# Moving the copies of the turned rests from VectorE to ScalarE in the second attention

## The chip, the cores and the metric

The kernel runs on one core of a Trainium2 chip. A core has TensorE (PE, matrix products and transposes), VectorE (DVE), ScalarE (ACT), GpSimd (POOL) and SyncE (SP, which issues transfers). Each takes its instructions in order from its own queue; they meet only at semaphores, which one raises and another waits for. The metric is the device time of one execution in microseconds (us), median of several runs.

## The reference

Two layers run over x, 4 batches of 512 tokens with 128 values. Each layer adds a cross-attention to a context of 154 tokens and then a mixture of experts, both on the layer norm of x (weights, masks and biases left out here):

```
x = x + L0_xattn(layernorm(x), ctx)       # 16 heads of 64
x = x + L0_ffn(layernorm(x))              # 16 experts, 8 chosen, and a shared one
x = x + L1_xattn(layernorm(x), ctx)       # 16 heads of 8
x = x + L1_ffn(layernorm(x))              # 8 experts

# L1_xattn, for each batch and head:
scores = q @ k.T / sqrt(8)                # 512 x 154
attn   = softmax(scores)
out    = attn @ v                         # 512 x 8 for each head, 128 for all
h      = relu(out @ W1 + b1);  result = h @ W2 + b2
```

The change touches L1_xattn alone, the second attention.

## The kernel before, in words

The second attention runs over four batches (`b`), and in each over four groups (`g`) of four heads (`i`): 16 slots a batch. Batch 0 and batch 3 are written out, batches 1 and 2 are a loop (`chunks`). The queues are pipelined by hand: all five functions below follow the same order of slots, and each keeps its own place in it.

In slot (g, i) TensorE issues the scores of the next head (`score`, L1912), four products of 128 tokens by 154 keys. VectorE finds the negative maximum of each row (`scan`, L1767), ScalarE takes the exponential with that bias and sums the rows (L1688, four instructions a slot, one for each 128 tokens `t`), VectorE takes the reciprocal (L1772), and GpSimd multiplies (`norm_head`, L1561 and L1562).

The probabilities then have to be turned, so that keys lie on partitions. A row has 154 of them: 128 go through the array as one tile for each head, and the 26 left of all four heads are collected in a tile of their own, the rests. So a group has five turns, heads 0 to 3 and the rests (`turn_head`, L1925), each four transposes into one of two PSUM banks (`turn`, alternating). One group behind the scores, TensorE turns head i in slot i, and in the last slot head 3 and then the rests. Each turned bank is copied to SBUF (`turn_out`, L1778): heads into `probs1_t`, rests into `probs1_rt`. VectorE makes all five copies, each in the slot behind its transposes; the last two, head 3 and rests, so fall into the first slot of the next group, behind that slot's scan and reciprocal. At the end of a batch they come before the scan of the next one, since the batch's function ends with what is still due.

In the first slot of each group TensorE issues `mix` for the group turned last: eight matmuls of L1935 over `probs1_t` and then two of L1937 over `probs1_rt` (an instruction of the source can be two of the trace), which add up in the bank `acc1`. It waits until all five copies of that group are out:

```
pe.wait_ge(turned1_out, 20 * b + (5 * g + 5))
```

`turned1` counts turned banks, `turned1_out` counts copies. Behind `mix` TensorE turns head 0 of the next group, and then does what else the slot holds (`layer1_slots`): products for the next batch's queries (Q0 to Q3) and keys (K0, K1), values (V, VR), the feed-forward of the batch before (W1a, W1b, W2), its layer norm turned (XN), the router's product (LT) and its turning (LTT). ScalarE and VectorE take such results out one slot later (`use`): on ScalarE between the second and third exponential of a slot, on VectorE behind the copies. `keys_hi` (L1666) rounds keys on ScalarE at the end of slot (0, 3), where there is a next batch but one. `mix_out` (L1670) takes `acc1` out on ScalarE when a batch is complete, in slot (1, 0) of the next.

Behind the four batches each engine finishes what is due (in `main`) and goes on with the second mixture of experts; ScalarE's first work there is to round four weight tiles (L2171).

Of the kernel before, what the change touches and what calls it, by code (L numbers as in the profile page):

```python
# [26 lines left out]
ACT = mybir.ActivationFunctionType  # L27
# [8 lines left out]
BATCH, SEQ = 4, 512  # L36
# [14 lines left out]
GROUPS = 4  # L51
GH = HEADS // GROUPS
# [86 lines left out]
def layer1_slots(post, nxt):  # L139

    return {
        (0, 0): ["Q3"], (0, 1): ["K0"] * nxt, (0, 2): ["K1"] * nxt, (0, 3): [],
        (1, 0): ["V", "VR"], (1, 1): ["W1a"] * post, (1, 2): ["W1b"] * post, (1, 3): ["W2"] * post,
        (2, 0): [], (2, 1): [], (2, 2): ["XN"] * post, (2, 3): ["LT"] * post,
        (3, 0): ["Q0"] * nxt, (3, 1): ["Q1"] * nxt, (3, 2): ["Q2"] * nxt, (3, 3): ["LTT"] * post,
    }
# [11 lines left out]
def program(nc, a, out):  # L161
    stack = ExitStack()

    def sem(name):
        return stack.enter_context(nc.semaphore(name))

    def sb(where, name, shape, dtype=F32):
        return where.enter_context(nc.sbuf_tensor(name, shape, dtype))

    with stack:  # L170
# [97 lines left out]
        with ExitStack() as l1:  # L268
# [9 lines left out]
            probs1_t = sb(l1, "probs1_t", [P, GH, SEQ])  # L278
            probs1_rt = sb(l1, "probs1_rt", [P, SEQ])
# [32 lines left out]
        turn = [psum[:, 4 + n, :] for n in range(2)]  # L312
# [93 lines left out]
        turned1 = sem("turned1")  # L406
        turned1_out = sem("turned1_out")
# [39 lines left out]
        def chunks(eng, body):  # L447

            body(0, 0, 1)
            with eng.Fori(1, BATCH - 1) as b:  # L450
                body(b, 1, 1)
            body(BATCH - 1, 1, 0)
# [6 lines left out]
        def row(x, b):  # L459

            return x[:, bass.ds(b, 1), :].rearrange("p a n -> p (a n)")
# [23 lines left out]
        def settled(eng):  # L485

            eng.wait_ge(x_loaded, 16)
# [1023 lines left out]
        def uses1_before(b):  # L1511

            if isinstance(b, int) and b == 0:
                return n_first
            if isinstance(b, int) and b == BATCH:
                return n_first + n_one + n_each * (BATCH - 2) + n_last
            return (b - 1) * n_each + (n_first + n_one)
# [102 lines left out]
        def attention1_scalar(act):  # L1620
            def weights():
                act.wait_ge(l1_loaded, L1_LOADS)
                nc.scalar.activation(wq1[0][:], wq1_raw, ACT.Copy).then_inc(wq1_hi, 1)
                nc.scalar.activation(gate1[0][:], gate1_raw, ACT.Copy).then_inc(wq1_hi, 1)

            def use(event, b, uses, before):

                n, kind = uses[event], event[0]
                held = first1[n - 1] if uses is FIRST_USES1 else work1
                if event in ("W2", "LT", "LTT"):  # L1630
                    return
                if event == "XN":
                    settled(act)
                act.wait_ge(work1_ready, before + n)
                if kind == "Q":
                    i = int(event[1])
                    nc.scalar.activation(q1[:, i, :], held, ACT.Identity, bias=bq_col[:, i:i + 1]).then_inc(split1_hi, 1)
                elif kind == "K":
                    half = int(event[1])
                    for q in range(2 * half, 2 * half + 2):  # L1640
                        last = nc.scalar.activation(kf[:, q, :], held[:, CTX * (q % 2):CTX * (q % 2) + CTX], ACT.Identity,
                                                    bias=bk_col[:, q:q + 1], scale=DH1 ** -0.5)
                    last.then_inc(work1_free, 1)
                elif event == "V":
                    nc.scalar.activation(v1_main[:].rearrange("p (i g s) -> p i g s", i=QUADS, g=GROUPS)[:, :, :, 0:DH1],
                                         held[:, 0:D].rearrange("p (i g d) -> p i g d", i=QUADS, g=GROUPS), ACT.Copy)\
                        .then_inc(work1_free, 1)
                elif event == "VR":
                    for i in range(QUADS):
                        rows = slice(RPAD * i, RPAD * i + RPAD)  # L1650

                        step = V1_STEP + DH1
                        last = nc.scalar.activation(
                            v1_rem[rows, RPAD * i:RPAD * i + step * GROUPS].rearrange("p (g s) -> p g s", s=step)[:, :, 0:DH1],
                            held[rows, RPAD * i:RPAD * i + RPAD].rearrange("p (g d) -> p g d", g=GROUPS), ACT.Copy)
                    last.then_inc(work1_free, 1)
                elif event in ("W1a", "W1b"):
                    k = int(event == "W1b")
                    nc.scalar.activation(hid_t[:, k, :], held, ACT.Relu, bias=b1_col[:, k:k + 1]).then_inc(work1_free, 1)
                elif event == "XN":  # L1660
                    nc.scalar.activation(row(xt_b[0], b - 1), held, ACT.Copy).then_inc(split1_hi, 1)

            def keys_hi(written):

                act.wait_ge(work1_free, written)
                nc.scalar.activation(khi[:], kf[:], ACT.Copy, scale=lo_rows).then_inc(khi_ready, 1)  # L1666

            def mix_out(b):
                act.wait_ge(mixed1, b + 1)
                nc.scalar.activation(att_t, acc1, ACT.Identity, bias=bv_col).then_inc(mixed1_out, 1)  # L1670

            def first(kind):
                act.wait_ge(bk_scaled, 1)
                for event in LAYER1_FIRST:
                    if event[0] == kind:
                        use(event, 0, FIRST_USES1, 0)
                if kind == "K":
                    keys_hi(FIRST_USES1["K1"])

            def body(b, post, nxt):  # L1680
                slots, uses, before = layer1_slots(post, nxt), USES1[post, nxt], uses1_before(b)
                waiting = []
                for g in range(GROUPS):
                    for i in range(GH):
                        for t in range(NT):
                            if t % 2 == 0:
                                act.wait_ge(scores1_scanned, 32 * b + (8 * g + 2 * i + t // 2 + 1))
                            last = nc.scalar.activation(probs1[g % 2][:, i, t, :], scores[i % 2][:, t, 0:CTX], ACT.Exp,  # L1688
                                                        bias=neg_max[g % 2][:, i, t:t + 1],
                                                        accum_out=den[g % 2][:, i, t:t + 1])  # L1690
                            if t % 2:
                                last.then_inc(probs1_ready, 1)
                            if t == 1:

                                for event in waiting:
                                    use(event, b, uses, before)
                        waiting = slots[g, i]
                        if nxt and (g, i) == (0, 3):
                            keys_hi(before + uses["K1"])
                        if post and (g, i) == (1, 0):  # L1700
                            mix_out(b - 1)
                        if not post:
                            if (g, i) == (1, 0):
                                act.wait_ge(l1_const, 4)
                            xa_ends[0]((g, i))
                for event in waiting:
                    use(event, b, uses, before)

            xa_ends = []

            def main(xa_end):
                xa_ends.append(xa_end)
                chunks(act, body)

            def end(event):
                if event == "mix":
                    mix_out(BATCH - 1)
                else:
                    use(event, BATCH, END_USES1, uses1_before(BATCH))
            return weights, first, main, end  # L1720

        def attention1_vector(dve):
# [49 lines left out]
                nc.vector.reciprocal(rden[g % 2][:, i, :], den[g % 2][:, i, :]).then_inc(recip1_ready, 1)  # L1772

            def turn_out(b, g, i):
                u = 5 * (g % 4) + i
                dve.wait_ge(turned1, 20 * b + (5 * g + i + 1))
                dst = probs1_t[:, i, :] if i < GH else probs1_rt[:]
                nc.vector.tensor_copy(dst, turn[u % 2]).then_inc(turned1_out, 1)  # L1778

            def first():  # L1780
                for event in LAYER1_FIRST:
# [746 lines left out]
```

## Time and profile before

| | |
|---|---|
| Median of 3 runs | 868.33 us (867.69 to 868.69) |
| Profiled execution | 867.03 us, of which the span is 865.2 us |
| Second attention | about 448 to 641 us of the span |
| TensorE, share of the span busy | 90%, mean granted clock 0.944 |
| VectorE, ScalarE, GpSimd | 69%, 62%, 53% |

The span is the time from the first to the last instruction that the profile has; the execution's time has what lies around it too. Times in the views are us from the span's start. A granted clock of 1.00 is TensorE's full speed, 2.4 GHz, and 0.50 is 1.2 GHz; a value between them is a mean over a stretch that has both.

### The profile page before, as it was taken

How to read it: one execution, taken by the hardware profiler on the slowest of the kernel's cores; microseconds unless marked ns; L12 is line 12 of the kernel's file. 1: busy time of each engine (PE TensorE's matmuls, PEld its weight loads, DVE VectorE, ACT ScalarE, POOL GpSimd, SP SyncE). 2: the span in 40 equal slices, each digit the busy share in tenths (PEclk: the TensorE clock that was granted, in tenths of full speed). 3: DMA queues.
4: the chain of work that ended last, by engine and by line, in shares of the span. 5: the costliest groups of instructions: out<-in, count | busy, mean ns of one | idle time of the engine just before them, and what ended most of it. 6: DMA issues, size and time to landing. Idle time of an engine off the chain costs nothing.

```text
span 865.2 us, 14024 instructions
## 1 busy us (share of the span) xinstructions
PE 778.0 (90%) x4169; PEld 579.0 (67%) x4169; DVE 599.3 (69%) x1444; ACT 537.3 (62%) x1656; POOL 454.2 (53%) x556
## 2 busy tenths in 40 slices
PE   8899998998998988999988787887877999999997
PEld 7776675676665766777766565565645777668785
DVE  2567757767573875777856777677747996788785
ACT  1357646645652664555557675757647787768785
POOL 0345453543443874766677675655535444465464
PEclk8879999999999999999995998989899999899999
DMA  9400000300000333323510000000000002222120
GB/s 221 177 1 2 1 1 1 100 1 1 4 1 1 100 98 113 122 97 119 210 60 0 1 2 0 1 0 1 1 1 1 0 1 76 67 67 75 58 76 26
DMA packets 18781, 40.75 MB, mean 47 GB/s; under 512 B 2656, under 2 KB 9056, under 8 KB 18336
## 3 DMA queue, kind: packets, MB, share of 16 engines
q1 hardware_dynamic: 16688, 36.81, 13.2%
q10 hardware_dynamic: 2032, 3.20, 1.5%
q8 instruction: 29, 0.48, 0.2%
q14 instruction: 32, 0.26, 0.1%
HBM read 38.76 MB, written 1.25 MB: 46 GB/s over the span
## 4 chain that ended last, share of the span: by engine, by line
PE 50%; DVE 15%; POOL 13%; issue 12%; ACT 7%; DMA 1%; POOLq 0%; SPq 0%; DVEq 0%; ACTq 0%
POOL h_lo L1401 6%; PE psum L496 6%; PE psum L498 5%; PE psum L497 5%; PE psum L1036 4%; PE psum L1073 3%; PE psum L2105 3%; POOL probs L1562 3%; PE psum L2107 3%; PE psum L2106 3%; PE psum L1052 2%; PE psum L1126 2%; PE psum L1044 2%; ACT probs L1688 2%; PE psum L1925 1%
## 5 line engine op out<-in xcount | busy, mean ns | idle before, releaser
L1688 ACT ACTIVATE probs<-psum,neg_max 128x154 f32<-128x154 f32 x256 | 97.0, 405 | 42.2 <-DVE neg_max L1767 42.1
L1401 POOL TENSOR_TENSOR h_lo<-h,h_hi 128x512 fp32r<-128x512 f32 x68 | 87.8, 1292 | 49.8 <-ACT h_hi L1344 49.6
L673 ACT ACTIVATE probs<-psum,neg_max 128x150 f32<-128x150 f32 x256 | 95.0, 393 | 25.0 <-DVE neg_max L794 25.0
L2245 POOL TENSOR_TENSOR h_lo<-h,h_hi 128x512 fp32r<-128x512 f32 x40 | 54.1, 1352 | 58.1 <-ACT h_hi L2194 57.9
L546 POOL TENSOR_TENSOR rests<-probs,rden 128x88 f32<-128x88 f32 x64 | 21.5, 335 | 100.1 <-DVE rden L822 99.9
L2342 DVE TENSOR_TENSOR h<-psum,shares 128x512 f32<-128x512 f32 x80 | 53.9, 685 | 20.1 <-ACT psum L2184 19.0
L1562 POOL TENSOR_TENSOR probs<-probs,rden 128x512 f32<-128x512 f32 x64 | 66.7, 1042 | 0.0
L548 POOL TENSOR_TENSOR probs<-probs,rden 128x512 f32<-128x512 f32 x64 | 66.7, 1042 | 0.0
L828 DVE COPY probs_t<-psum 128x512 f32<-128x512 f32 x64 | 43.4, 677 | 29.8 <-PE psum L1126 29.8
L1366 ACT ACTIVATE psum<-psum 128x512 f32<-128x512 f32 x64 | 37.2, 582 | 41.5 <-PE psum L498 41.0
L1469 DVE TENSOR_TENSOR gated<-psum,shares 128x512 f32<-128x512 f32 x64 | 44.0, 688 | 24.0 <-ACT psum L1366 23.8
L1767 DVE TENSOR_REDUCE neg_max<-psum 128x2 f32<-128x308 f32 x128 | 54.9, 471 | 7.1 <-PE psum L1912 6.7
L794 DVE TENSOR_REDUCE neg_max<-psum 128x2 f32<-128x300 f32 x128 | 54.4, 463 | 7.7 <-PE psum L498 6.4
L2184 ACT ACTIVATE psum<-psum,b_cols 128x512 f32<-128x512 f32 x80 | 52.5, 658 | 11.5 <-PE psum L498 10.3
L1561 POOL TENSOR_TENSOR rests<-probs,rden 128x104 f32<-128x104 f32 x64 | 23.1, 362 | 69.3 <-DVE rden L1772 68.9
L496 PE MATMUL psum<-xt_bhi,w_both 128*128 (+1 forms) x136 | 56.3, 414 | 3.2 <-DVE h L1474 1.8
L1912 PE MATMUL psum<-keys,q 128*128 128x154 f32 (+1 forms) x256 | 51.3, 323 | 8.2 <-ACT probs L1688 6.2
L1344 ACT ACTIVATE h_hi<-h 128x512 fp32r<-128x512 f32 x68 | 42.6, 626 | 25.9 <-DVE h L1474 22.6
L2194 ACT ACTIVATE h_hi<-h 128x512 fp32r<-128x512 f32 x80 | 49.9, 625 | 11.3 <-DVE h L2342 10.9
L2105 PE MATMUL psum<-h_hi,w2s_hi 128*128 128x512 f32 x128 | 54.1, 423 | 3.0 <-POOL h_lo L2245 2.0
L1688 ACT ACTIVATION_READ_ACCUMULATOR probs<-psum,neg_max 128x1 f32 x256 | 56.6, 221 | 0.0
L1778 DVE COPY probs_t<-psum 128x512 f32<-128x512 f32 x64 | 43.0, 676 | 19.2 <-PE psum L1925 18.9
(262 smaller groups left out, 2341.4 us busy)
## 6 DMA issues: line engine op xcount, KB each, us to landing
shares<-share_dram SPq DMA_DIRECT2D x32, 512.0 KB, 3.7
shares<-share_dram SPq DMA_DIRECT2D x20, 256.0 KB, 3.4
raw<-in_w SPq DMA_DIRECT2D x2, 2048.0 KB, 11.2
raw<-in_w SPq DMA_DIRECT2D x1, 3264.0 KB, 13.0
share_first<-share_dram SPq DMA_DIRECT2D x8, 256.0 KB, 3.4
x_tok<-in_x SPq DMA_DIRECT2D x4, 256.0 KB, 14.7
act<-share_dram SPq DMA_DIRECT2D x4, 256.0 KB, 3.6
out<-x_tok SPq DMA_DIRECT2D x4, 256.0 KB, 3.1
```

Of the source, the lines that this page charges most:

```text
L496: nc.tensor.matmul(dst, w[0], x[0], start=True, stop=False)
L548: nc.gpsimd.tensor_tensor(rows[:, :, 0:MAIN], rows[:, :, 0:MAIN], r.to_broadcast([P, NT, MAIN]), ALU.mult)\
L673: last = nc.scalar.activation(probs[g % 2][:, head, t, :], scores0[t][:, h, :], ACT.Exp, bias=neg_max[g % 2][:, head, t:t + 1], accum_out= ...
L794: nc.vector.tensor_reduce(neg_max[g % 2][:, pair, t], scores0[t], AX.X, ALU.max, negate=True)\
L1401: nc.gpsimd.tensor_tensor(h0_lo[e % SPLITS][:], h0[e % 2][:], h0_hi[e % SPLITS][:].bitcast(F32), ALU.subtract)\
L1562: nc.gpsimd.tensor_tensor(rows[:, :, 0:MAIN], rows[:, :, 0:MAIN], r.to_broadcast([P, NT, MAIN]), ALU.mult)\
L1688: last = nc.scalar.activation(probs1[g % 2][:, i, t, :], scores[i % 2][:, t, 0:CTX], ACT.Exp, bias=neg_max[g % 2][:, i, t:t + 1], accum_ou ...
L1767: nc.vector.tensor_reduce(neg_max[g % 2][:, i, t], scores[i % 2][:, t, 0:CTX], AX.X, ALU.max, negate=True)\
L2105: nc.tensor.matmul(dst, w[0], h, start=start, stop=False)
L2184: nc.scalar.activation(dst, up1[u % 4], ACT.Gelu_apprx_tanh, bias=b1_cols[:, u:u + 1]).then_inc(gelu_done, 1)
L2245: engine.tensor_tensor(h1_lo[u % 4][:], src[u % 4][:], h1_hi[u % 4][:].bitcast(F32), ALU.subtract)\
L2342: nc.vector.tensor_tensor(h1[u % 4][:], act1_held[u % 2], shares1[:, e % RING1, :], ALU.mult).then_inc(h1_done, 1)
```

## The change

VectorE no longer copies the rests: `turn_out` returns for i == GH (4). A new function of ScalarE, `rest_out`, does it with an ACTIVATE Copy. It stands in the first slot of a group, between the second and third exponential, and so one slot after the transposes in TensorE's order: in slot (g, 0) the rests of group g - 2 (for g below 2 these belong to the batch before). The last two copies stand behind all slots, before ScalarE goes on to the second mixture. So that the counter `turned1_out` keeps its meaning, `rest_out` waits for the four copies of heads before it, and VectorE's copy of head 0 waits for the copy of the rests before it.

```
+            def rest_out(b, g):
+
+                u = 5 * (g % 4) + GH
+                act.wait_ge(turned1, 20 * b + (5 * g + GH + 1))
+                act.wait_ge(turned1_out, 20 * b + (5 * g + GH))
+                nc.scalar.activation(probs1_rt[:], turn[u % 2], ACT.Copy).then_inc(turned1_out, 1)
...
                             if t == 1:
 
+                                if i == 0 and not (isinstance(b, int) and b == 0 and g < 2):
+                                    rest_out(b, g - 2)
                                 for event in waiting:
                                     use(event, b, uses, before)
...
                 chunks(act, body)
+                rest_out(BATCH - 1, GROUPS - 2)
+                rest_out(BATCH - 1, GROUPS - 1)
...
             def turn_out(b, g, i):
+                if i == GH:
+                    return
                 u = 5 * (g % 4) + i
                 dve.wait_ge(turned1, 20 * b + (5 * g + i + 1))
-                dst = probs1_t[:, i, :] if i < GH else probs1_rt[:]
-                nc.vector.tensor_copy(dst, turn[u % 2]).then_inc(turned1_out, 1)
+                if i == 0 and not (isinstance(b, int) and b == 0 and g == 0):
+                    dve.wait_ge(turned1_out, 20 * b + 5 * g)
+                nc.vector.tensor_copy(probs1_t[:, i, :], turn[u % 2]).then_inc(turned1_out, 1)
```

## Rows read from the trace of the kernel before

**Rows 1.** The page, part 1: busy us, share of the span, instructions.

```profile
PE 778.0 (90%) x4169; PEld 579.0 (67%) x4169; DVE 599.3 (69%) x1444; ACT 537.3 (62%) x1656; POOL 454.2 (53%) x556
```

**Rows 2.** Busy us by stretch: PE, PEld, DVE, ACT, POOL, clock, DMA.

```profile
464.00:641.00 177.00, 144.96 (x892) 101.08 (x891) 127.05 (x323) 115.84 (x533) 108.10 (x147) 0.92 0.00 1
...
571.00:578.00 7.00, 6.30 (x27) 5.21 (x31) 6.47 (x17) 5.16 (x25) 4.10 (x6) 0.51 0.00 0
```

**Rows 3.** Waits, 455 to 640 us: us in total, times, longest.

```profile
DVE probs_t L1778 <- PE psum L1925: 18.9, 13, 2.5
...
PE psum L1935 <- DVE probs_rt L1778: 6.1, 8, 1.0
```

**Rows 4.** Timeline, fourth group of batch 0: start, us, instruction, [idle before <- releaser].

```profile
479.99 0.66 DVE L1778 COPY probs_t<-psum 128x512 f32<-128x512 f32 x1
...
480.57 0.68 DVE L1778 COPY probs_rt<-psum 128x512 f32<-128x512 f32 x1
...
481.31 1.06 PE L1935 MATMUL psum<-probs_t,v_main 128*32 128x512 f32 x8 [0.95 <-DVE probs_rt L1778]
```

**Rows 5.** Timeline, start of batch 1.

```profile
492.25 0.68 DVE L1778 COPY probs_rt<-psum 128x512 f32<-128x512 f32 x1
492.85 0.85 DVE L1767 TENSOR_REDUCE neg_max<-psum 128x2 f32<-128x308 f32 x2
...
492.98 1.06 PE L1935 MATMUL psum<-probs_t,v_main 128*32 128x512 f32 x8 [0.66 <-DVE probs_rt L1778]
493.35 0.39 ACT L1688 ACTIVATE probs<-psum,neg_max 128x154 f32<-128x154 f32 x1 [1.79 <-DVE neg_max L1767]
...
493.73 0.38 ACT L1688 ACTIVATE probs<-psum,neg_max 128x154 f32<-128x154 f32 x1
...
496.28 0.69 ACT L1637 ACTIVATE q<-psum,cols 128x512 fp32r<-128x512 f32 x1 [0.59 <-PE psum L498]
```

**Rows 6.** ScalarE by line: count, busy us, mean ns, idle before.

```profile
L637 ACT ACTIVATE mixed_t<-psum 128x512 f32<-128x512 f32 x32 | 17.4, 594 | 42.6 <-PE psum L1044 42.6
```

**Rows 7.** Timeline, start of batches 2 and 3.

```profile
540.85 1.20 PE L1912 MATMUL psum<-keys,q 128*128 x8 [0.32 <-issue]
...
541.34 0.86 DVE L1767 TENSOR_REDUCE neg_max<-psum 128x2 f32<-128x308 f32 x2
...
541.98 1.06 PE L1935 MATMUL psum<-probs_t,v_main 128*32 128x512 f32 x8
...
588.71 1.10 PE L1912 MATMUL psum<-keys,q 128*128 128x154 f32 x8
...
589.74 1.06 PE L1935 MATMUL psum<-probs_t,v_main 128*32 128x512 f32 x8
```

**Rows 8.** Timeline, second group of batch 1.

```profile
503.39 0.46 ACT L1688 ACTIVATE probs<-psum,neg_max 128x154 f32<-128x154 f32 x1
...
503.97 1.06 PE L1935 MATMUL psum<-probs_t,v_main 128*32 128x512 f32 x8 [0.97 <-DVE probs_rt L1778]
```

**Rows 9.** Timeline, third and fourth group of batch 1.

```profile
514.20 0.69 DVE L1778 COPY probs_t<-psum 128x512 f32<-128x512 f32 x1
...
515.86 0.64 PE L1935 MATMUL psum<-probs_t,v_main 128*32 128x512 f32 x4
...
527.36 0.66 DVE L1778 COPY probs_t<-psum 128x512 f32<-128x512 f32 x1
...
529.08 1.08 PE L1935 MATMUL psum<-probs_t,v_main 128*32 128x512 f32 x4
```

**Rows 10.** Timeline, the end of the second attention.

```profile
631.72 1.18 ACT L2171 ACTIVATE w1s_hi<-raw 128x512 fp32r<-128x512 f32 x2
...
638.20 0.69 DVE L1778 COPY probs_rt<-psum 128x512 f32<-128x512 f32 x1 [0.15 <-PE psum L1925]
...
641.11 0.69 ACT L1670 ACTIVATE xn_in<-psum,cols 128x512 f32<-128x512 f32 x1 [7.17 <-PE psum L1937]
```

**Rows 11.** Timeline, the layer norm of batch 1 turned, in batch 2.

```profile
571.53 1.11 PE L1890 MATMUL psum<-ident,xn_out 128*128 128x128 f32 x4 [1.57 <-DVE xn_out L717]
```

## The prediction

> **What bounds the kernel now.** I read the page first, then the busy time of the stretch that changes, then its waits, then the timeline at every place where rests are copied. The page says that TensorE is busy nine tenths of the span [rows 1], but that is an average over four stages. In the second attention, from 464 to 641 us, TensorE is busy 145 of 177 us, VectorE 127, ScalarE 116 and GpSimd 108 [rows 2]: nobody is full, so the stretch is a round of waits and what counts is who is late at each hand-over. The hand-over in question: `mix` (eight matmuls of L1935, two of L1937) starts only when the copy of the rests has landed. The waits put 6.1 us in 8 cases on exactly that [rows 3], and the timeline at a plain group start shows it: VectorE copies head 3 at 479.99 and the rests at 480.57, this ends at 481.25, and `mix`, which had stood idle for 0.95 us, starts at 481.31 [rows 4]. So wherever the rests land later than `mix` would else start, the whole round moves, because after `mix` TensorE goes on in order with the next transposes, and ScalarE and VectorE wait for what these release: ScalarE's q at 496.28 waited for TensorE's L498 [rows 5].
>
> **What the change removes and adds.** 16 copies of 0.68 us leave VectorE [rows 4]; 16 Copies come onto ScalarE, each behind the second of four exponentials of a slot, each with two waits. ScalarE's own plain copy of the same shape from PSUM takes 0.594 us [rows 6]; I take that; the nearest others bound it at 0.58 and 0.69 (q in [rows 5], with a bias column). A landed copy starts the next engine 0.06 us later (481.25 to 481.31, [rows 4]); I use 0.06 for VectorE to ScalarE too. The copy of the rests still may not start before head 3's is done, so the two copies stay in series: only the engine of the second changes. What VectorE gains is 0.60 us at a group start (480.57 less 479.99 is the pitch of such a copy). VectorE gets one wait more, ahead of head 0 of the next group; that copy needs transposes that TensorE issues behind `mix`, and `mix` waits for the same event, so this wait never ends last.
>
> **(a) Start of batches 1, 2, 3: three copies.** Here VectorE copies the rests at the end of the batch, before it scans the new scores. In the new order ScalarE copies them behind two exponentials of the new batch, which need that scan. Batch 1: the copy now starts at 492.25, the scan at 492.85, the exponentials at 493.35 and 493.73, `mix` at 492.98 [rows 5]. Afterwards the scan moves up into the place of the copy, 492.25; the first exponential comes 0.50 later as now, 492.75; two at 0.38 (493.35 to 493.73) are through at 493.51; the copy takes 0.59, and 0.06 more brings `mix` to 494.16, against 492.98: 1.18 us late. Batch 2: the scan can't move up, because the scores that it reads are only started at 540.85; it stays near 541.34 (I take 541.30), so `mix` comes at 541.30 + 0.50 + 0.76 + 0.59 + 0.06 = 543.21, against 541.98: 1.23. Batch 3: the scores start at 588.71; with the same 0.45 the scan is at 589.16 and `mix` at 591.07, against 589.74: 1.33 [rows 7]. In batches 2 and 3 `mix` doesn't wait for the rests at all now (no idle time before it), so this is a wait where there was none. Sum 3.74 us. Bounds: 0 each if the round behind has slack that takes it up, and 1.5 each if the scan gains nothing anywhere. I take the full sum, as the next steps (`mix`, transposes, q on ScalarE, q on VectorE, scan) each wait for the one before.
>
> **(b) Second group of batches 1, 2, 3 (the rests of the batch before): three copies.** In batches 1 and 2 ScalarE is behind there, since it has just rounded the keys: its second exponential starts at 503.39 and is through at 503.77, and the copy and 0.06 give 504.42, against `mix` at 503.97: 0.45 late [rows 8]. Batch 2 has the same pattern 49 us later: 0.45. Batch 3 rounds no keys and is a plain place: head 3's copy ends, 0.06, 0.59, 0.06, against VectorE's back-to-back pitch: 0.05. Sum 0.95.
>
> **(c) Third and fourth group of batches 1 to 3: six copies.** In the third group TensorE has W2 and scores to do ahead of `mix`: head 3's copy ends at 514.89, so the rests land at 515.54, and `mix` starts at 515.86 for reasons of its own; the slack is 0.26. In the fourth (the router's product stands ahead) it is 528.02, 528.67 and 529.08; the slack is 0.35 [rows 9]. Cost 0. The 0.6 us that VectorE wins here buys nothing: next it waits for TensorE's W2 or scores. ScalarE's last two exponentials come about 1 us later, under `mix`, whose first eight matmuls alone run 1.06 us [rows 4]. If that cover failed, the reciprocals, and with them GpSimd and the turns, would be late by the 0.4 us that 1 us has over the 0.60 won, at each of the 11 group starts inside the batches.
>
> **(d) Batch 0 and the end: four copies.** At 480.57 it is 479.99 + 0.66 + 0.06 + 0.59 + 0.06 = 481.36 against 481.31: 0.05 [rows 4]. The other three start when TensorE's transposes of the rests end, as at 638.20 [rows 10]; there ScalarE's 0.59 against 0.69 gains 0.1 each, 0.3. The last one has a price to watch: ScalarE now rounds four weights of the mixture from 631.72 on, in its idle time, and will be held until the last rests are turned. It would round them from 638.8 on; two run 1.18, so four end at 641.2 at the latest, and its next duty, copying the result of `mix`, comes at 641.11 [rows 10]. I cost it at 0; if they don't overlap, it is 0.1.
>
> **Sum.** 3.74 + 0.95 + 0.05 - 0.3 = 4.4 us more. The profiled execution took 867.03 us, 865.2 of it the span; it would take 871.4. It lies 1.3 us under the median of the runs, 868.33, which the change takes to 872.7.
>
> **Rivals.** *TensorE's clock falls after the new gaps.* The trace has such places: after 1.57 us without work at 571.53 the granted clock is 0.51 from 571 to 578, about 1.2 in place of 2.4 GHz, and there TensorE is busy 6.30 us [rows 2, 11]. At full clock that work would be at most half, 3.1 us, less; some stands beside other engines' work, so I take 2. Batch 1's gap grows to 0.66 + 1.18 = 1.8 us, batches 2 and 3 get 1.2 and 1.3. One fall: 874.7; three: 878.7. For it: 1.8 is over 1.57. Against: TensorE is busy on both sides of it. The Trainium skill warns of just this (TensorE: Matmul & The Clock Gate, "HAM oscillation — how this bites in real kernels"): idle gaps between bursts of matmuls throttle the engine, and the next burst starts cold. The trace agrees at 571 us; by that rule each new gap that is long enough makes the change dearer still.
> *The same, with the other sign.* There are three such stretches, each behind the turning of a layer norm (from 523, 571 and 619 us). What stands around these gaps shifts by up to 4 us, and the trace doesn't show how near they are to not slowing TensorE at all; without one or two of them it is 870.7 or 868.7.
> *The delay is taken up.* If (a) is absorbed by later waits, 0.7 us is left and the time is 869.0. Against it: the chain of (a).
> *VectorE was the bound.* If at the 11 group starts inside the batches the next scan sets the pace, each gains 0.60 us, 6.6 in all; less the 3.7 of (a) this is 865.4. It decides as soon as TensorE is ready for the transposes behind `mix` before VectorE is. For it: 127 us busy. Against: VectorE waits 18.9 us, in 13 cases, for just these transposes [rows 3].
>
> **How the numbers follow.** The forecast, 871.0 to 874.2, has 0.55; a fall of the clock 0.17; a slow stretch less 0.13; delay taken up 0.09; VectorE the bound 0.06. About 0.2%, 1.7 us, is what can be told from no change. Slower by more than this: 0.55 + 0.17 + 0.08 of the fewer slow stretches = 0.80. Within: 0.05 + 0.09 = 0.14. Faster: 0.06. The range 868.3 to 877.5 leaves out VectorE as the bound, several falls of the clock and half of the delay taken up.
>
> **What would show it.** Right: `mix` at the three batch starts has ScalarE's copy as its releaser, and some 1.2 us later behind the scores; at the second group of batches 1 and 2 0.4 later; at groups three and four no idle time before `mix`; the end of the stretch 4 us later and everything behind it as before. Wrong: a stage at the batch start as long as now; rounding of weights that ends after 641 plus the shift; a different number of slow stretches between 464 and 641; VectorE's waits for the transposes behind `mix` getting shorter instead of longer.

## The result, and the profile after

| | before | after |
|---|---|---|
| Median of 5 runs | 868.33 us (865.20 to 868.69) | 874.18 us (870.55 to 875.58) |
| Ratio, 95% interval | | 1.009 (1.0062 to 1.0117) |
| Profiled execution / its span | 867.03 / 865.2 us | 870.55 / 868.5 us |
| Second attention, from the `mix` of batch 0's fourth group to the last `mix` | 157.64 us | 165.41 us |

The change makes the kernel slower, by more than was forecast: 872.7 over 868.33 is 1.0050, under the interval, although 874.18 lies in the range. The two medians are 5.9 us apart, a quotient of 1.0067 that lies inside the interval; by the ratio it is 7.8 us, 5.4 to 10.2.

The two profiled executions can't simply be subtracted. That of after is the fastest of its five runs, and it reached the stretch early, with the same code ahead of it: the `mix` of batch 0's fourth group starts at 477.45 against 481.31 [rows 4], 3.86 us earlier. The last `mix` starts at 642.86 against 638.95, 3.91 us later, so the stretch between them grew by 7.8 us while the span grew by 3.3. Profiles are compared below inside this part, called "the stretch".

The page's first part, the kernel after (engine, busy us, share of the span, instructions):

```profile
PE 778.1 (90%) x4169; PEld 576.8 (66%) x4169; DVE 590.8 (68%) x1428; ACT 545.6 (63%) x1672; POOL 453.8 (52%) x556
```

Against [rows 1] TensorE's work is the same, VectorE has 16 instructions and 8.5 us less, ScalarE 16 and 8.3 us more. The work moved as it should; the time went into waits. The waits of the second attention, after (455 to 643 us: us in total, times, longest):

```profile
DVE probs_t L1792 <- PE psum L1939: 26.3, 13, 3.3
...
PE psum L1949 <- ACT probs_rt L1673: 10.4, 9, 1.8
```

`mix` waits 10.4 us for ScalarE's copy where it waited 6.1 for VectorE's, and VectorE, relieved, waits 26.3 us in place of 18.9 for the transposes behind `mix` [rows 3]. The timeline shows where (start, us, instruction, idle before and its releaser): start of batch 1, its second, third and fourth group, starts of batches 2 and 3, and the end.

```profile
488.38 0.85 DVE L1778 TENSOR_REDUCE neg_max<-psum 128x2 f32<-128x308 f32 x2
...
488.88 0.39 ACT L1695 ACTIVATE probs<-psum,neg_max 128x154 f32<-128x154 f32 x1 [1.19 <-DVE neg_max L1778]
...
489.26 0.38 ACT L1695 ACTIVATE probs<-psum,neg_max 128x154 f32<-128x154 f32 x1
...
489.63 0.59 ACT L1673 ACTIVATE probs_rt<-psum 128x512 f32<-128x512 f32 x1
...
490.27 0.64 PE L1949 MATMUL psum<-probs_t,v_main 128*32 128x512 f32 x4 [1.80 <-ACT probs_rt L1673]
...
501.03 0.68 ACT L1673 ACTIVATE probs_rt<-psum 128x512 f32<-128x512 f32 x1
...
501.75 0.64 PE L1949 MATMUL psum<-probs_t,v_main 128*32 128x512 f32 x4 [1.47 <-ACT probs_rt L1673]
...
513.47 0.60 ACT L1673 ACTIVATE probs_rt<-psum 128x512 f32<-128x512 f32 x1
...
514.41 0.64 PE L1949 MATMUL psum<-probs_t,v_main 128*32 128x512 f32 x4
...
526.51 0.60 ACT L1673 ACTIVATE probs_rt<-psum 128x512 f32<-128x512 f32 x1 [0.20 <-DVE probs_t L1792]
...
527.24 0.64 PE L1949 MATMUL psum<-probs_t,v_main 128*32 128x512 f32 x4
...
540.94 1.08 PE L1949 MATMUL psum<-probs_t,v_main 128*32 128x512 f32 x4 [1.19 <-ACT probs_rt L1673]
...
594.11 0.64 PE L1949 MATMUL psum<-probs_t,v_main 128*32 128x512 f32 x4 [1.39 <-ACT probs_rt L1673]
...
642.21 0.60 ACT L1673 ACTIVATE probs_rt<-psum 128x512 f32<-128x512 f32 x1 [5.53 <-PE psum L1939]
...
642.70 1.14 ACT L2185 ACTIVATE w1s_hi<-raw 128x512 fp32r<-128x512 f32 x2
643.74 1.14 ACT L2185 ACTIVATE w2s_hi<-raw 128x512 fp32r<-128x512 f32 x2
645.02 0.69 ACT L1677 ACTIVATE xn_in<-psum,cols 128x512 f32<-128x512 f32 x1
```

At the start of batch 1 the chain reads off line by line: scan, first exponential 0.50 us later, second 0.38 later, copy, and 0.05 us after the copy has ended `mix`, after 1.80 us without work where there were 0.66 [rows 5]. In the third and fourth group `mix` has no idle time before it, as before [rows 9].

How long each part of the stretch takes, from one `mix` to the next, shows what else is there. Busy time by stretch, after (PE, PEld, DVE, ACT, POOL, granted clock of TensorE, DMA share): batch 0's fourth group, the first and second group of batch 1, then the 4 us behind the two `mix` at 501.75 and 540.94.

```profile
477.45:490.27 12.82, 9.07 (x55) 6.28 (x55) 8.80 (x20) 8.58 (x37) 5.73 (x9) 1.00 0.00 1
490.27:501.75 11.48, 8.61 (x57) 6.19 (x57) 7.14 (x17) 9.02 (x40) 6.68 (x11) 1.00 0.01 1
501.75:514.41 12.66, 12.04 (x76) 8.20 (x77) 5.82 (x15) 9.69 (x44) 9.24 (x12) 0.87 0.00 1
503.00:507.00 4.00, 3.60 (x19) 1.97 (x18) 0.69 (x1) 1.76 (x7) 2.37 (x3) 0.58 0.00 0
...
540.50:544.00 3.50, 3.06 (x10) 0.89 (x11) 0.53 (x2) 1.86 (x9) 2.71 (x5) 0.51 0.00 0
```

The kernel before in the part that answers to the third of these lines:

```profile
503.97:515.86 11.89, 10.64 (x76) 7.52 (x76) 7.13 (x18) 9.53 (x44) 9.74 (x13) 1.00 0.01 1
```

The first two parts are longer by the copy's delay alone: 12.82 against 11.67 (481.31 to 492.98), 11.48 against 10.99 (492.98 to 503.97), both at full clock. The third has a `mix` that nothing delays at its end, and still takes 12.66 in place of 11.89: just behind the gap of 1.47 us TensorE's granted clock is 0.58, that is mostly 1.2 GHz, and it is busy 12.04 us for work that took 10.64. After has three such slow places that before lacks, behind `mix` at 501.75, 540.94 and 553.82. They cost 0.8, 1.4 and 1.5 us: 12.66 less 11.89; 12.88 (540.94 to 553.82) less 10.99 and less 0.5 for the late copy at its end; 13.40 (553.82 to 567.22) less 11.88. The three slow places behind the layer norms are there in both kernels, but in after they lie elsewhere in the round and the first is shorter: from 523 to 530 us the granted clock is 0.76, in before 0.52. Two parts beside them, those that start at 514.41 and 629.16, take 0.4 and 0.6 us less than before, and the 7.8 us hold that too.

### The profile page after: what moved, and what is told of

Read it like the earlier page. It is cut to its first block, busy times and chain, and to the rows that moved or that the text cites. A ratio compares the mean times of both kernels' runs of the same rounds, so it can differ in the third digit from the quotient of the medians.

```text
span 868.5 us, 14055 instructions
## 1 busy us (share of the span) xinstructions
PE 778.1 (90%) x4169; PEld 576.8 (66%) x4169; DVE 590.8 (68%) x1428; ACT 545.6 (63%) x1672; POOL 453.8 (52%) x556
## 3 DMA queue, kind: packets, MB, share of 16 engines
HBM read 38.76 MB, written 1.25 MB: 46 GB/s over the span
## 4 chain that ended last, share of the span: by engine, by line
PE 48%; DVE 15%; POOL 14%; issue 13%; ACT 8%; DMA 1%; POOLq 0%; SPq 0%; DVEq 0%; ACTq 0%
POOL h_lo L1401 7%; PE psum L496 6%; PE psum L498 5%; PE psum L497 5%; PE psum L1036 4%; PE psum L1073 3%; PE psum L2119 3%; POOL probs L1562 3%; PE psum L2121 3%; PE psum L2120 3%; PE psum L1126 2%; PE psum L1052 2%; PE psum L1044 2%; ACT probs L1695 2%; PE psum L1939 1%
## 5 line engine op out<-in xcount | busy, mean ns | idle before, releaser
L1792 DVE COPY probs_t<-psum 128x512 f32<-128x512 f32 x64 | 43.1, 677 | 26.6 <-PE psum L1939 26.3
L2198 ACT ACTIVATE psum<-psum,b_cols 128x512 f32<-128x512 f32 x80 | 52.6, 658 | 11.8 <-PE psum L498 10.4
```

The lines of the kernel that those rows point to most:

```text
L2198: nc.scalar.activation(dst, up1[u % 4], ACT.Gelu_apprx_tanh, bias=b1_cols[:, u:u + 1]).then_inc(gelu_done, 1)
```

## The experiments

Each ratio is against the kernel before, run on the same chip. "In the stretch" compares one profiled execution of each kernel, from `mix` to `mix` as above, so it has no interval.

### Which of the copies cost?

Four kernels carry a part of the change. In the condition at the call of `rest_out` only the groups named remain; the others stay on VectorE (the copies at the end too, in all but the two runs that say so). `turn_out` has the matching condition.

```
-                                if i == 0 and not (isinstance(b, int) and b == 0 and g < 2):
+                                if i == 0 and g in PART and not (isinstance(b, int) and b == 0 and g < 2):
                                     rest_out(b, g - 2)
# batch starts put back on VectorE:  PART = (1, 2, 3), end on ScalarE
# batch starts only:                 PART = (0,)
# second groups only:                PART = (1,)
# third and fourth groups, end:      PART = (2, 3), end on ScalarE
```

Batch starts put back. 

> Theory 1, the landing: the change costs what `mix` waits longer, 3.7 us at the three batch starts and 0.9 us at the second groups, and on top of it stretches of slow TensorE clock behind the gaps that grew. Here VectorE copies the rests at the three batch starts again, ScalarE the other 13. Then 0.95 + 0.05 - 0.3 = 0.7 us are left and fewer slow stretches: 868.5 to 870.5. Theory 2, the engine: ScalarE's added work costs wherever it stands, 5.85 / 16 = 0.37 us a copy. Then 13 copies cost 4.8 us: about 873.

Measured: 1.0034 (1.0015 to 1.0054), 869.91 against 866.48 us; in the stretch +4.6. That is more than the 0.7 us of the late landings left: the slow places behind the second groups of batches 1 and 2 are still there, and these parts take 13.4 and 13.5 us, before 11.9 each.

Batch starts only. 

> ScalarE copies the rests at the three batch starts alone, VectorE the other 13. Theory 1: 3.7 us, with a slow stretch or two 5 to 6: 871.5 to 874.5, most of the loss of the whole change. Theory 2: three copies of 0.37: 869.4.

Measured: 1.0081 (1.0052 to 1.0110), 873.37 against 866.48 us; in the stretch +4.6.

Second groups only. 

> ScalarE copies only the three rests that fall into the second group of a batch, VectorE the other 13. Landing alone: 0.45 + 0.45 + 0.05, about 1 us over the kernel before. Landing and clock: TensorE's gap ahead of `mix` grows from 0.97 to 1.47 us at two places, and in the profile of the changed kernel and of the one with the batch starts given back slow stretches began right there, which lengthened the group behind by some 1.5 us each: 2 to 4 us over the kernel before.

Measured: 1.0066 (1.0037 to 1.0095), 871.86 against 865.96 us; in the stretch +3.7.

Third and fourth groups and the end, ten copies. 

> ScalarE copies the rests in the third and fourth groups and the two at the end, 10 in all; VectorE the six at batch starts and second groups. Landing: `mix` has slack there, so no change, -0.5 to +0.5 us. Engine: 10 x 0.37 = 3.7 us over the kernel before. If VectorE's relief is worth something, 10 x 0.6 = 6 us under it.

Measured: 0.9994 (0.9974 to 1.0014), 865.31 against 865.96 us; in the stretch +0.3.

So ten of the sixteen copies cost nothing that can be measured, and the six at the batch starts and second groups carry it all. The surprise is the second groups: priced at 0.95 us together, they cost 3.7 in one profile and about 6 (1.0037 to 1.0095 is 3 to 8 us) over the runs. The timeline of TensorE, second groups only, and busy time behind that `mix`:

```profile
502.64 1.91 PE L1949 MATMUL psum<-probs_t,v_main 128*32 128x512 f32 x8 [1.48 <-ACT probs_rt L1673]
...
516.18 1.06 PE L1949 MATMUL psum<-probs_t,v_main 128*32 128x512 f32 x8
```

```profile
502.00:506.00 4.00, 3.36 (x10) 0.91 (x11) 0.43 (x2) 1.33 (x7) 4.00 (x5) 0.59 0.00 0
```

The `mix` behind the gap of 1.48 us takes 1.91 us for its first eight matmuls in place of 1.06, at a granted clock of 0.59, and the part up to the next `mix` 13.54 us where before takes 11.89: 1.65 us for one slow place. In batch 2 it is 13.33 against 11.88, 1.45.

The parts don't add over the runs. Batch starts put back and batch starts only are +2.9 and +7.0 us by their ratios, 9.9 together, against 7.8 for the whole; the intervals are wide enough for that. Batch starts only and second groups only are +7.0 and +5.7, 12.7 together, in the stretch 4.6 and 3.7, 8.3 together. That the runs give more than the profiles stays open. The slow places fall differently in each kernel. With batch starts only, there is one behind the gap of 1.17 us at 545.45, none behind the longer gap of 1.82 at 495.77, and one at 603 to 607 us where the idle times just ahead are 0.72 and 0.3 us.

### Is it the engine, or the time at which the copy lands?

The order alone, with the copy left on VectorE: at a batch start the rests are copied behind the scan and the reciprocal, as late as in the change.

```
                         elif begun:
                             recip(b, g - 1, GH - 1)
+                        if not begins and (g, i) == (0, 0):
+                            turn_out(b, -2, GH)
...
-                for args in turns:                     # end of a batch: head 3 and the rests
+                for args in turns[:1 if nxt else 2]:   # the rests only behind the last batch
```

> The kernel before, all copies on VectorE, but at the three batch starts the copy of the rests stands behind the scan of the new scores and the reciprocal, in place of ahead of them. By the rows of before the copy would start 0.95 us after the scan's new start at 492.25, at 493.2, and `mix` at 493.95 in place of 492.98. Theory 1: about 1 us at each of the three starts, no matter which engine copies: 871 to 873.5. Theory 2: ScalarE's work is as before: 868.3.

Measured: 1.0028 (1.0006 to 1.0050), 869.85 against 866.48 us; in the stretch +2.0. Timeline, this kernel, start of batch 1:

```profile
489.53 0.85 DVE L1767 TENSOR_REDUCE neg_max<-psum 128x2 f32<-128x308 f32 x2
...
490.51 0.66 DVE L1778 COPY probs_rt<-psum 128x512 f32<-128x512 f32 x1
491.22 0.64 PE L1937 MATMUL psum<-probs_t,v_main 128*32 128x512 f32 x4 [1.65 <-DVE probs_rt L1778]
```

ScalarE does nothing new here and the kernel is slower all the same: `mix` waits 1.65 us for VectorE. The parts that end at the three batch starts are 0.95, 0.61 and 1.25 us longer than before, 2.8 in all. The slow places are those behind the layer norms, as in before, the second and third of them shorter (granted clock 0.76 over 7 us each, in before 0.51 and 0.53), so the stretch grows by less.

The engine alone: all sixteen copies on ScalarE as in the change, but at the head of the slot, ahead of its four exponentials.

```
+                    if i == 0 and not (isinstance(b, int) and b == 0 and g < 2):
+                        rest_out(b, g - 2)
                     for t in range(NT):
...
-                                if i == 0 and not (isinstance(b, int) and b == 0 and g < 2):
-                                    rest_out(b, g - 2)
```

> The changed kernel with one thing moved: ScalarE copies the rests at the start of the slot, ahead of its first exponential, still behind VectorE's copy of head 3. Landing: the scan of the new batch is no longer ahead of the copy, so by the rows of before `mix` comes at 493.04, 504.03 and 481.36 (0.06 late each) and not late at all where scores stand ahead of it: 0 to 1 us over the kernel before, and the 7 us are gone. If the engine were to blame, 16 copies on ScalarE still cost 5 us or more.

Measured: 0.9996 (0.9977 to 1.0014), 866.46 against 866.80 us; in the stretch -0.2. Timeline, this kernel, start of batch 1:

```profile
488.36 0.60 ACT L1673 ACTIVATE probs_rt<-psum 128x512 f32<-128x512 f32 x1 [0.81 <-DVE probs_t L1792]
...
489.01 0.64 PE L1949 MATMUL psum<-probs_t,v_main 128*32 128x512 f32 x4 [0.73 <-ACT probs_rt L1673]
```

The gap is 0.73 us, near the 0.66 of before [rows 5], and the whole cost is gone with the engine changed. So the choice of engine costs nothing that can be measured; the place behind two exponentials costs it all.

### Is the rest TensorE's clock?

The change as it is, with four matmuls of 512 columns put into the gap ahead of `mix` at the batch starts and second groups. They write a bank whose content is overwritten later, and nothing waits for them.

```
+                    if i == 0 and not begins and g < 2:
+                        fill(4, ...)     # waits for the bank, then 4 x nc.tensor.matmul(work1, wq1[0][:, 0, :], row(xt_a[0], 0), ...)
                     mix(...)
```

> The changed kernel, and in the gaps ahead of `mix` at the batch starts and second groups of batches 1 to 3 TensorE runs four matmuls of 128x512 (0.23 us each) into a bank that nobody reads then. They end before the rests land, so `mix` starts no later. Landing and clock: without those slow stretches the loss falls to the late landings, 4.5 to 5.5 us over the kernel before, and no slow stretch begins at a batch start or second group. If the slow clock behind the grown gaps has nothing to do with TensorE's rest in them: as the changed kernel, 7 to 8 us over the kernel before.

Measured: 1.0054 (1.0032 to 1.0077), 870.59 against 865.96 us; in the stretch +4.7. Timeline of TensorE, this kernel, the 4 us at and behind the second group's `mix` in batches 1 and 2, and the parts that end at the starts of batches 2 and 3:

```profile
503.23 1.13 PE L1915 MATMUL psum<-xt_a_hi,wq_hi 128*128 128x512 f32 x4
504.86 1.07 PE L1954 MATMUL psum<-probs_t,v_main 128*32 128x512 f32 x8 [0.50 <-ACT probs_rt L1673]
```

```profile
504.00:508.00 4.00, 3.14 (x18) 1.23 (x16) 1.20 (x4) 2.53 (x11) 4.00 (x5) 1.00 0.00 0
555.00:559.00 4.00, 2.78 (x16) 1.23 (x16) 0.97 (x3) 2.53 (x11) 4.00 (x5) 1.00 0.00 0
...
529.86:544.01 14.15, 11.36 (x65) 7.33 (x64) 9.76 (x23) 8.32 (x35) 5.37 (x9) 0.96 0.01 1
580.11:593.35 13.24, 10.44 (x63) 7.18 (x63) 9.77 (x23) 8.58 (x37) 5.54 (x10) 1.00 0.00 0
```

The kernel before in the parts that answer to the last two lines:

```profile
529.08:541.98 12.90, 10.21 (x60) 6.72 (x59) 9.23 (x21) 6.75 (x28) 4.62 (x7) 0.96 0.00 1
577.94:589.74 11.80, 9.43 (x61) 6.59 (x60) 8.70 (x20) 6.62 (x27) 4.63 (x7) 1.00 0.00 0
```

With the gap cut to 0.50 us by useless work the granted clock stays at 1.00 and the first eight matmuls take 1.07 us. None of the added slow places is left and the copies are as late as in the change: the parts that end at the three batch starts are 1.15, 1.25 and 1.44 us longer than before, at the same granted clock as before. What remains, 4.7 us in the stretch and 4.6 over the runs, is near the sum of the prediction, 4.4. The difference to the change, 165.41 less 162.30 or 3.1 us in the stretch, is what the clock took by these two profiles; the three places by themselves, as read above, come to 3.7.

The same filling on the kernel before: six such matmuls ahead of the transposes of the layer norm.

```
+                    if uses is not END_USES1:
+                        fill(6, ...)
                     pe.wait_ge(xn1_ready, b)
```

> The kernel before, with six such matmuls in the gap of 1.57 us ahead of the turning of each layer norm inside the batches (522, 571, 618 us), where a slow stretch of about 7 us follows. A price for the clock by itself: if work in the gap keeps it up, each of the three is worth about 2 us: 4 to 6 us under the kernel before. If the slow stretches come from something else: no change.

Measured: 0.9984 (0.9963 to 1.0006), 864.79 against 865.96 us; in the stretch -1.3. Busy time where the slow places of batches 1 and 2 were or would be, this kernel:

```profile
520.00:527.00 7.00, 5.23 (x27) 3.64 (x25) 6.41 (x18) 4.89 (x24) 3.55 (x7) 0.90 0.00 0
569.00:576.00 7.00, 4.93 (x28) 3.31 (x26) 6.46 (x18) 5.05 (x25) 3.69 (x6) 1.00 0.00 0
```

Of the three slow places behind the layer norms two are gone and one is shorter, for 1.3 us in all in the profile; over the runs the gain is not clear of none, and the 4 to 6 us that were expected are excluded. VectorE is busy 6.4 and 6.5 of the 7 us, which fits that most of TensorE's slow work there lay beside it; no run shows this by itself.

### Can the copy land earlier still?

Head 3 and the rests are copied into different tiles and from different banks, so nothing but the shared counter keeps them in series. With a counter of its own, `rest_out` waits for its transposes alone and VectorE's added wait goes. First with the call left behind the second exponential.

```
-                act.wait_ge(turned1_out, 20 * b + (5 * g + GH))
-                nc.scalar.activation(...).then_inc(turned1_out, 1)
+                nc.scalar.activation(...).then_inc(rest1_out, 1)
...
-                if i == 0 and not (...): dve.wait_ge(turned1_out, 20 * b + 5 * g)
...
-                pe.wait_ge(turned1_out, 20 * b + (5 * g + 5))      # mix
+                pe.wait_ge(turned1_out, 16 * b + (4 * g + 4))
+                pe.wait_ge(rest1_out, 4 * b + (g + 1))
...
                 # turn_head: the wait for a free bank is split between the two counters in the same way
```

> The other half of the version with copies side by side: counters of their own, but ScalarE's copy behind the second exponential as in the changed kernel. Landing: the batch starts are as late as in the changed kernel (3.7 us and the slow clock behind it), the plain places gain about 0.2: 4 to 7 us over the kernel before. If the wait for head 3's copy were the cause, it would be as fast as the version with both, 3 us under the kernel before.

Measured: 1.0080 (1.0052 to 1.0109), 874.39 against 866.80 us; in the stretch +11.9, with eight slow places in the profiled run. Two of them, busy time, this kernel, at the start of batch 1 and behind its second group:

```profile
492.00:495.00 3.00, 2.87 (x9) 0.70 (x10) 0.22 (x2) 1.56 (x9) 2.41 (x4) 0.53 0.00 0
505.00:509.00 4.00, 3.65 (x12) 1.26 (x13) 0.18 (x1) 1.05 (x6) 3.87 (x4) 0.61 0.00 0
```

As slow as the change, and as late: without the wait for head 3 the exponentials still hold the copy back, and `mix` at the start of batch 1 stands idle for 1.82 us as it did for 1.80. Now with the call at the head of the slot.

```
+                    if i == 0 and not (isinstance(b, int) and b == 0 and g < 2):
+                        rest_out(b, g - 2)
                     for t in range(NT):
...
```

> ScalarE copies all rests, but at the start of the slot, ahead of its first exponential, and beside VectorE's copy of head 3: the two have counters of their own, so neither waits for the other, and `mix` waits for both. Theory 1: `mix` starts up to 0.6 us earlier than in the kernel before wherever it waited for the rests (8 places there, 6.1 us idle): 863.5 to 867. Theory 2: the 16 copies still load ScalarE: 872 to 874.

Measured: 0.9966 (0.9943 to 0.9989), 862.90 against 866.48 us; in the stretch -2.5. Timeline, this kernel, second group of batches 1 and 3:

```profile
499.11 0.66 ACT L1673 ACTIVATE probs_rt<-psum 128x512 f32<-128x512 f32 x1
...
499.92 0.64 PE L1951 MATMUL psum<-probs_t,v_main 128*32 128x512 f32 x4 [0.82 <-ACT probs_rt L1673]
...
594.22 0.60 ACT L1673 ACTIVATE probs_rt<-psum 128x512 f32<-128x512 f32 x1 [0.17 <-PE psum L1940]
594.25 0.66 DVE L1790 COPY probs_t<-psum 128x512 f32<-128x512 f32 x1
...
594.96 0.64 PE L1951 MATMUL psum<-probs_t,v_main 128*32 128x512 f32 x4 [0.37 <-DVE probs_t L1790]
```

In batch 3 the two copies run side by side, and `mix` waits 0.37 us, for head 3. In batches 1 and 2 ScalarE first rounds the keys, and `mix` waits 0.82 us for the rests. The next kernel copies these two ahead of the rounding (`keys_hi`):

```
+                    if not (isinstance(b, int) and b == 0):
+                        rest_out(b, -1)
                     keys_hi(...)
...
                         # and no rest_out(b, -1) at the head of slot (1, 0) in these batches
```

> The version with the copies side by side and early, and in the second group of batches 1 and 2, where `mix` still waits 0.82 us for the rests behind the rounding of keys, the copy stands ahead of this rounding. Landing: `mix` then waits only for head 3's copy, up to 0.45 us earlier at two places: another 0.5 to 0.9 us, 3.5 to 4 us under the kernel before.

Measured: 0.9944 (0.9923 to 0.9965), 861.40 against 866.80 us; in the stretch -4.0. Both of these `mix` now wait 0.37 us for head 3. Last, the kernel with its own counter and the early call, with the six filling matmuls ahead of the layer norm's transposes.

> The version with the copies side by side and early, and six matmuls in the gap ahead of each turned layer norm. In the kernel before such matmuls took away most of the three slow stretches and about 1.3 us by the profile. If the two add up: 4 to 5 us under the kernel before.

Measured: 0.9926 (0.9904 to 0.9948), 859.89 against 866.80 us; in the stretch -4.0, one slow place left of three. That the filling gains here, beside the 0.9966 without it, is likely but not settled: the two intervals just meet. Three kernels that move the same sixteen copies beat both the kernel before and the change; the rounding of keys and the filling were not tried together.

## Why the prediction came out as it did

**(a) Batch starts: right.** 1.18 us was worked out for batch 1, and 12.82 less 11.67 is 1.15; the releaser, the order and the moved-up scan are as described. Batches 2 and 3 have gaps of 1.19 and 1.39 us where none were. The parts that end there are 0.8 and 2.0 us longer, but slow places of the layer norms reach into them otherwise than before; with the gaps filled, at the granted clock of before, they are 1.25 and 1.44 longer, against 1.23 and 1.33 forecast. The rival that the delay is taken up falls: with the same late order on VectorE the parts are 0.6 to 1.25 us longer, and with the clock's share filled away the delay stays.

**(b) Second groups: the delay right, the cost not.** ScalarE rounds keys in every batch that has a next one, so in batches 1 and 2 and not in 3, as the prediction had it. 0.45 us late was forecast, 11.48 less 10.99 is 0.49 (and 0.10 in batch 3 against 0.05). What was missed is what the gap does: it grows from 0.97 us [rows 8] to 1.47, and behind it TensorE runs at half clock, in batches 1 and 2 of both this kernel and the three others that have that gap. That is 0.8 and 1.5 us in the change and 1.65 and 1.45 with the second groups only, about 1.6 to 3.3 times the delay itself.

**(c) Third and fourth groups: right.** No idle time before `mix`, and ten copies, these among them, cost nothing (0.9974 to 1.0014).

**(d) Batch 0 and the end: right but for 0.1 us.** Batch 0's fourth group stands idle for 1.05 us ahead of `mix` where it was 0.95, for 0.05 forecast. The copy lands 0.1 us sooner at the two last places: the idle time before `mix` is 0.25 and 0.69 us where it was 0.35 and 0.78. The third place, in batch 0's third group, lies ahead of the stretch. The last copy holds ScalarE until 642.8, the four weights follow until 644.9, and its next duty at 645.02 comes 2.16 us after the last `mix`, as before (638.95 to 641.11): the cover just holds.

**The step that failed is the clock.** The sum had it at nothing, and the rival had 0.17 and looked only at the three batch starts. Of these one, 540.94, was followed by a slow place; the longest, 1.80 us, which spoke for the rival, was not. The second groups' gap stood in [rows 8] with its 0.97 us and was never put beside the 1.57 of [rows 11]. A term of some 3 us was left out of a sum of 4.4: three falls, which is the rival's mechanism and not the forecast's. That 874.18 still lies in the forecast's 871.0 to 874.2 is luck, as the ratio puts the loss at 7.8 us and not at 4.4; and the rival's own figure for three falls, 878.7, missed because of its price. The price of 2 us was too high: 0.8 to 1.65 behind a `mix`, and 0.4 to 0.6 behind a layer norm (1.3 us for two and a part), which also answers the rival of fewer slow stretches. That rival did not come about: the three are in the profile after, one of them shorter.

The Trainium skill (TensorE: Matmul & The Clock Gate, "HAM oscillation — how this bites in real kernels") says that idle gaps between bursts throttle TensorE so that the next burst starts cold. The trace agrees at 501.75 us, 1.47 us without work and then a granted clock of 0.58 from 503 to 507 us, and with the gap filled it is 1.00. The section's case has waits for transfers that are longer than any gap here. For this kernel the rows decide: gaps of 1.17 to 1.57 us were followed by a fall, while 1.80 us ahead of 490.27 and 1.65 us in the kernel with the late order were followed by 1.00.

**VectorE was not the bound.** The rival is excluded twice: VectorE's wait for the transposes grew to 26.3 us, and sixteen copies taken from it without delay gained nothing (0.9996).

## What to carry to other kernels

Work moved to another engine is priced by where it lands in that engine's order, ahead of which wait, and not by the engine's load: the same sixteen copies cost nothing at the head of the slot, and some 8 us two exponentials later. When an order widens an idle gap of TensorE, list every gap that grows, the small delays too, and price the work behind each at half clock as a possible cost beside the delay itself. When a shared counter puts independent copies in series, give each engine a counter of its own and check that it also runs early: the one without the other gained nothing here.

## What the runs showed of the hardware that was not expected

Gaps of 1.17 to 1.82 us without work between matmuls were in some cases followed by 1.2 GHz. Behind the second groups of batches 1 and 2 it was so in every profile in which the gap was 1.47 to 1.57 us, 8 of 8 (the change, the two parts that have it, and the kernel with its own counter and the late call), and in none with 0.37 to 1.00. At the batch starts it was so in 5 of the 9 gaps of 1.17 to 1.82 us that ScalarE's late copy made, and in none of three (0.97 to 1.65) that VectorE's made. So the length of one gap doesn't decide alone, and one slow place, at 603 us with batch starts only, has no such gap just ahead. What else decides was not found; where the falls come varies from kernel to kernel, one profile of each, and the size of the loss with it.
